# A graph kernel's last stage: quads taken in pairs, written out straight, with hand-overs a step apart

**Trace summary.** How to read it: one execution, slowest core, us unless ns; L and a number is a source line. 1 busy time by engine, 2 the same in 40 slices (tenths; PEclk the granted TensorE clock), 3 DMA queues, 4 the chain that set the end, 5 groups by cost and what they waited for, 6 DMA issues and landing times.

```text
span 1269.3 us, 23562 instructions
## 1 busy us (share of the span) xinstructions
PE 727.8 (57%) x2885; PEld 368.6 (29%) x2915; DVE 1143.2 (90%) x5751; ACT 1069.2 (84%) x4173; POOL 803.8 (63%) x788
## 2 busy tenths in 40 slices
PE   0766677666456666666666255655555555555551
PEld 0333333333222332322322032322333232232330
DVE  6999999999868888888887399999999999999993
ACT  1788888899569999999999378888888889988883
POOL 6777677760005555555555667777777777777634
PEclk9999999999869999999999567667676766768675
DMA  4688888887338878878787433343444444444420
GB/s 136 197 258 257 257 254 258 257 265 221 126 134 266 277 261 273 263 275 273 263 275 240 142 100 112 116 116 119 123 124 124 127 127 125 127 127 128 127 80 30
DMA packets 162495, 233.59 MB, mean 184 GB/s; under 512 B 22551, under 2 KB 102942, under 8 KB 162422
## 3 DMA queue, kind: packets, MB, share of 16 engines
q1 hardware_dynamic: 137334, 194.15, 47.2%
q0 software_dynamic: 25088, 38.81, 11.7%
HBM read 168.40 MB, written 77.09 MB: 193 GB/s over the span
## 4 chain that ended last, share of the span: by engine, by line
POOL 27%; ACT 21%; issue 19%; DVE 17%; DMA 7%; PE 6%; ACTq 1%; SPq 1%; DVEq 0%; POOLq 0%
POOL out_dram L474 15%; POOL gathered L435 12%; ACT work L1061 9%; DMA work<-in_x 6%; ACT ajunk L1038 6%; DVE work L507 4%; PE bank L1205 4%; ACT work L1092 2%; DVE junk L707 2%; DVE junk L695 2%; DVE work L685 1%; ACT work L1045 1%; PE bank L1206 1%; ACT work L1029 1%; ACT work L1028 1%
## 5 line engine op out<-in xcount | busy, mean ns | idle before, releaser
L435 POOL DMA_INDIRECT work<-in_x,xd_idx x196 | 195.5, 997 | 231.3 <-DVE work L802 184.4
L1205 PE MATMUL bank<-work,ident 128*128 128x512 f32 x392 | 235.2, 684 | 172.7 <-ACT work L1061 159.0
L435 POOL DMA_INDIRECT gathered<-node_rows,row_idx x196 | 213.0, 1087 | 68.2 <-issue 68.2
L474 POOL DMA_INDIRECT out_dram<-work,out_idx x196 | 194.2, 991 | 90.0 <-issue 57.3
L435 POOL DMA_INDIRECT gathered<-in_x,src_i x196 | 200.9, 1025 | 67.5 <-issue 60.9
L1038 ACT ACTIVATE ajunk<-bank 128x128 f32<-128x128 f32 x784 | 204.8, 290 | 29.4 <-ACT work L1029 15.5
L1061 ACT ACTIVATE work<-bank,work 128x128 f32<-128x128 f32 x784 | 223.9, 380 | 1.1 <-DVE work L653 0.4
L1303 PE MATMUL bank<-work,w2s 128*128 128x512 f32 x98 | 100.3, 1127 | 215.0 <-DVE work L956 215.0
L507 DVE BATCH_NORM_STATS2 work<-work 128x6 f32<-128x128 f32 x784 | 169.5, 278 | 12.0 <-DMA work<-in_x 10.9
L1038 ACT ACTIVATION_READ_ACCUMULATOR ajunk<-bank 128x1 f32 x784 | 173.4, 221 | 0.0
L1205 PEld LDWEIGHTS bank<-work,ident 128*128 128x128 f32 x392 | 63.7, 201 | 254.9 <-ACT work L1061 162.6
(11 more groups left out here) (208 smaller groups left out, 2085.8 us busy)
## 6 DMA issues: line engine op xcount, KB each, us to landing
work<-in_x SPq DMA_DIRECT2D x98, 512.0 KB
out_dram<-work SPq DMA_DIRECT2D x97, 512.0 KB
work<-in_src_flat SPq DMA_DIRECT2D x49, 256.0 KB, 5.4
work<-decay_flat SPq DMA_DIRECT2D x49, 256.0 KB
node_rows<-work SPq DMA_DIRECT2D x49, 256.0 KB
work<-in_weight_flat SPq DMA_DIRECT2D x49, 256.0 KB, 4.0
work<-cont_flat SPq DMA_DIRECT2D x49, 256.0 KB, 3.9
work<-in_attr SPq DMA_DIRECT2D x48, 256.0 KB, 2.9
```

The source lines that it names most:

```text
L435: nc.gpsimd.indirect_dma_start(dst, None, table, bass.IndirectOffsetOnAxis(ap=idx[:, t:t + 1], axis=0), bounds_check=bound, oob_is_err=Fal ...
L474: nc.gpsimd.indirect_dma_start(out, bass.IndirectOffsetOnAxis(ap=out_idx[:, t:t + 1], axis=0), o[s][:, j, :], None, bounds_check=last_node ...
L1205: mm(D[s][b][:, :], ident[:, :], xo[s][:, QUAD * b:QUAD * (b + 1), :], start=True, stop=False)
```

**Timings so far.**

| | value |
|---|---|
| time, median of 3 | 1270.79 us |
| the profiled execution: own time, span | 1271.13 us, 1269.3 us |
| busy, whole span | PE 57%, DVE 90%, ACT 84%, POOL 63% |
| 900 to 1100 us of the span, in the last stage | PE 110.36, DVE 199.35, ACT 179.31, POOL 154.71 us busy |
| granted TensorE clock there | 0.71 |
| 780 to 1220 us, the same stage | DVE busy 119.62 + 199.35 + 119.63 us |

**Task.**

```python
def reference(x, src, dst, attr, weight, W0, W1, b1, W2, b2, W3, b3):   # x: 100000 x 128, 25000 edges sorted by dst
    x = layernorm(x + attention_over_edges(x, src, dst, W0))             # first two stages
    bf = exp(-128 * (weight[:, None] - linspace(0, 1, 128)) ** 2)
    bf = ssp(bf @ W1 + b1)                                               # ssp(z) = softplus(z) - log 2
    bf = ssp(bf @ W2 + b2)
    msg = x[src] * attr * bf * smooth_cutoff(weight)[:, None]
    node = segment_prod(msg, dst, 100000)                                # product over the edges of a node
    return layernorm(x + ssp(node @ W3 + b3))
```

**Change tried.** The last stage is regrouped into steps of two quads (25 steps of a pair, the last with one quad, plus the lag), written out on every engine, with new orders on DVE, ACT, PE and SP. Statistics of a pair share their small operations; the scaling of gathered rows, two tiles of four on DVE before, is all on ACT; new rows are written over the loaded rows instead of into buffers of their own. A result of ACT is taken by DVE, and the other way round, in another part of the step or the next step. GpSimd issues a quad's scatter 14 loop turns after the turn that bears its number (5 before) and gathers 4 quads ahead of its turn (3 before).

```diff
+class Order:
+
+
+    def __init__(self, eng, sem):
+        self.eng, self.sem, self.n = eng, sem, 0
+
+    def add(self, ins):
+        self.n += 1
+        ins.then_inc(self.sem, 1)
+
+    def settle(self):
+
+        self.eng.wait_ge(self.sem, self.n)
...
-        wrow, attr_s, first_nodes, cont = take2(QE), take2(QUAD, F), take2(QUAD, F), take2(QE)
-        e0 = take(QE)
-        l1, l2, l3 = take(QE), take(QE), take(QE)
-        h1 = take(QE)
-        bf = take2(QE)
+        wrow, e0, attr_s = take2(QE), take2(QE), [take(QUAD, F) for _ in range(4)]
+        first_nodes, cont = [take(QUAD, F) for _ in range(4)], take2(QE)
+        h1, bf = take2(QE), [take(QE) for _ in range(4)]
         hn, hm = take2(QUAD, F), take2(QUAD, F)
         m, d0, d1 = take(QE), take(QE), take(QE)
...
+        prod, t_ = take2(QE), take2(QE)
...
-            return first_nodes[q] if isinstance(q, int) and q < 2 else G[:, bass.ds(QUAD * (q - 2), QUAD), :]
+            return first_nodes[q] if q < 4 else G[:, QUAD * (q - 4):QUAD * (q - 3), :]
...
+            def load_weights(q):
+                wait_past(sp, e0_ready, q - 1)
+                sp.dma_start(wrow[q % 2], weight_flat[bass.ds(q * QE, QE)].partition_broadcast(P)
+                             ).then_inc(wrow_in[q % 2], 16)
+
+            def load_nodes(q):
+                wait_past(sp, hn_ready, q - 3)
+                sp.dma_start(node_tiles(q), quad_rows(node_rows, q)).then_inc(ur_in[q % 4], 16)
+
+            def load_attr(q):
+                wait_past(sp, hm_ready, q - 3)
+                if q == NQ - 1:
 
                     whole, rest = divmod(E - q * QE, P)
                     for j in range(whole):
                         r = q * QE + j * P
-                        sp.dma_start(attr_s[slot][:, j, :], attr[r:r + P, :]).then_inc(attr_in[slot], 16)
+                        sp.dma_start(attr_s[q % 4][:, j, :], attr[r:r + P, :]).then_inc(attr_in[q % 4], 16)
                     if rest:
-                        sp.dma_start(attr_s[slot][0:rest, whole, :], attr[E - rest:E, :]).then_inc(attr_in[slot], 16)
+                        sp.dma_start(attr_s[q % 4][0:rest, whole, :], attr[E - rest:E, :]
+                                     ).then_inc(attr_in[q % 4], 16)
                 else:
...
+                    sp.dma_start(attr_s[q % 4], quad_rows(attr, q)).then_inc(attr_in[q % 4], 16)
+
+            def load_flags(q):
+                wait_past(sp, prod_ready, q - 1)
+                sp.dma_start(cont[q % 2], cont_flat[bass.ds(q * QE, QE)].partition_broadcast(P)
+                             ).then_inc(cont_in[q % 2], 16)
+
+            for p in range(NP + 2):
+                for q in quads(p - 2):
+                    load_flags(q)
+                for q in quads(p - 1):
+                    load_attr(q)
+                for q in quads(p):
+                    load_nodes(q)
+                for q in quads(p):
+                    load_weights(q)
...
+            LEAD = 4
+            LAG = 14
             for q in range(LEAD):
                 gather_rows(q)
...
+            for i in range(NQ + LAG):
+                if i >= LAG:
+                    scatter(i - LAG)
...
+            def modulate(q):
+
+                dve.wait_ge(hn_ready, q + 1)
+                dve.wait_ge(attr_in[q % 4], 16 * (q // 4 + (ATTR_LOADS if q == NQ - 1 else 1)))
+                wait_past(dve, m_T, q - 1)
+                v.tensor_tensor(hm[q % 2], hn[q % 2], attr_s[q % 4], ALU.mult).then_inc(hm_ready, 1)
+
+            def message(q):
+
+                dve.wait_ge(m_T, q + 1)
+                dve.wait_ge(bf_ready, q + 1)
+                v.scalar_tensor_tensor(m, bf[q % 4], kb2[:, :], MT[q % 2][:, :], ALU.add, ALU.mult).then_inc(m_ready, 1)
+
+            def factor(q):
+
+                dve.wait_ge(m_ready, q + 1)
+                dve.wait_ge(cont_in[q % 2], 16 * (q // 2 + 1))
+                mo.add(v.tensor_tensor(d0, m, cont[q % 2], ALU.mult))
+
+            def addend(q):
+                mo.settle()
+                mo.add(v.tensor_tensor(d1, m, d0, ALU.subtract))
+
+            def running_product(q):
+
+                mo.settle()
+                wait_past(dve, z3_done, q - 1)
+                if q:
+                    dve.wait_ge(prod_ready, q)
+                start = prod[1 - q % 2][:, QE - 1:QE] if q else 1.0
+                v.tensor_tensor_scan(prod[q % 2], d0, d1, start, ALU.mult, ALU.add).then_inc(prod_ready, 1)
+
+            def hidden(q):
+
+                dve.wait_ge(l1_ready, q + 1)
+                v.scalar_tensor_tensor(h1[q % 2], Z1[q % 2][:, :], nb1[:, :], h1[q % 2], ALU.max, ALU.add
+                                       ).then_inc(h1_ready, 1)
+
+            def filters(q):
+
+                dve.wait_ge(l2_ready, q + 1)
+                v.scalar_tensor_tensor(bf[q % 4], Z2[q % 2][:, :], nb2[:, :], bf[q % 4], ALU.max, ALU.add
+                                       ).then_inc(bf_ready, 1)
+
+            def soft_rows(q):
+
+                dve.wait_ge(l3_ready, q + 1)
+                v.scalar_tensor_tensor(t_[q % 2], Z3[q % 2][:, :], 0.0, t_[q % 2], ALU.max, ALU.add
+                                       ).then_inc(t_ready, 1)
+
+            def new_rows(q):
+
+                dve.wait_ge(t_ready, q + 1)
                 for j in range(QUAD):
...
+                    y_ = node_tiles(q)[:, j, :]
+                    ins = v.scalar_tensor_tensor(y_, y_, rnode[:, QUAD * q + j:QUAD * q + j + 1],
+                                                 t_[q % 2][:, j * P:(j + 1) * P], ALU.mult, ALU.add)
+                ins.then_inc(y_done, 1)
+
+            def new_stats(p, between):
+
+                s, n = p % 2, QUAD * len(quads(p))
+                wait_past(dve, yrs_ready, p - 1)
+                for q in quads(p):
+                    dve.wait_ge(y_done, q + 1)
+                    for j in range(QUAD):
+                        yo.add(v.bn_stats(yst[s][:, QUAD * (q % 2) + j, :], node_tiles(q)[:, j, :]))
+                between()
+                yo.settle()
+                variance(yo, yst[s][:, 0:n, :], *(x_[s][:, 0:n] for x_ in (ysm, ydf, yv2, ydd, yV)), yvar_ready,
+                         between)
+
+            def new_shift(p):
+
+                s, n = p % 2, QUAD * len(quads(p))
+                dve.wait_ge(yrs_ready, p + 1)
+                wait_past(dve, row_ready, 2 * p - 2)
+                v.scalar_tensor_tensor(ynm[s][:, 0:n], ysm[s][:, 0:n], -0.5, yrs[s][:, 0:n], ALU.mult, ALU.mult
+                                       ).then_inc(ynm_ready, 1)
+
+            def nothing_more():
+                pass
+
+            for p in range(NP + 5):
+                if quads(p - 4):
+                    new_shift(p - 4)
+                fill_in = [lambda q=q: filters(q) for q in quads(p - 2)]
+                fill_in += [lambda q=q: soft_rows(q) for q in quads(p - 3)]
+
+                def beside():
+                    if fill_in:
+                        fill_in.pop(0)()
+
+                if quads(p):
+                    row_stats(p, beside)
+                while fill_in:
+                    beside()
+                for q in quads(p - 2):
+                    message(q)
+                    factor(q)
+                    addend(q)
+                    running_product(q)
+                for q in quads(p - 1):
+                    hidden(q)
+                for q in quads(p - 3):
+                    new_rows(q)
+                for q in quads(p - 1):
+                    modulate(q)
+                if quads(p - 3):
+                    new_stats(p - 3, nothing_more)
+                if quads(p):
+                    norm_factors(p, nothing_more)
...
+            def log_terms(ls, zs, bias, done):
+                for l, z in zip(ls, zs):
+                    lo.add(a(l, z, ACT.Abs, bias=bias))
+                if ls:
+                    lo.settle()
+                for l in ls:
+                    lo.add(a(l, l, ACT.Exp, scale=-1.0))
+                if ls:
+                    lo.settle()
+                for l in ls:
+                    a(l, l, ACT.Ln, bias=one).then_inc(done, 1)
...
+            def scale_rows(p):
+                act.wait_ge(fac_ready, p + 1)
+                for q in quads(p):
+                    wait_past(act, hm_ready, q - 1)
                     for j in range(QUAD):
-                        ins = a(o[s4][:, j, :], y[s4][:, j, :], ACT.Identity, bias=ynm[s4][:, j:j + 1],
-                                scale=yrs[s4][:, j:j + 1])
+                        i = QUAD * (q % 2) + j
+                        ins = a(hn[q % 2][:, j, :], G[:, QUAD * q + j, :], ACT.Identity,
+                                bias=bnm[p % 2][:, i:i + 1], scale=brc[p % 2][:, i:i + 1])
+                    ins.then_inc(hn_ready, 1)
+
+            def hidden_terms(p):
+                for q in quads(p):
+                    act.wait_ge(z1_done, q + 1)
+                    wait_past(act, z2_done, q - 1)
```

(222 more changed lines are left out.)

178 lines of the change are left out of this document (23 added, 155 removed).

**Effect.** Slower: a run takes 3.3% more time than it did.

The changed kernel took 1315.6 us (median of 4 runs, 1314.06 to 1316.85) against 1272.57 us before on the same chip (median of 4, the three runs above and one more): the ratio is 1.0334, 95% interval 1.0296 to 1.0372. The profiled execution's span went from 1269.3 to 1314.9 us, 45.6 us more, and all but 0.7 us of it lies in the last stage: its first row statistics start at 714.1 us before and 714.8 us after, earlier than the "about 740 us" given above.

The account below looks back on a forecast made before the run. The prediction took a closed loop of waits through DVE, PE and ACT to bound the last stage: 23.5 us a pair, taken as 22.8. 24 pairs add some 29 us and the net drain about 6, giving 1306 us, between 1266 and 1338.

Parts of the forecast that it names:

- the ring: Last stage: DVE's opening wait for ACT's deviations closes a loop through Z2 behind Z3; 23.5 us a pair against 21.6 before.
- Direction: Whole kernel: slower, 1306 us; chances slower by over 1% 0.68, within 1% 0.18, faster by over 1% 0.14.
- Terms of the ring: From DVE's step start: second scan's end 12.9 us, Z3 2.3, two Z2 2.07 each, filter terms 3.7, deviations 0.5.
- the TensorE clock might rise in time: PE's longer burst in a pair step: a rising clock would remove up to 1.9 us of Z2; 22.8 us taken.
- Work without the ring: Pair step as pure work: DVE 20.3 us, ACT 20.9; 10.45 us a quad, gaining some 17 us over 49 quads.
- The deeper drain, net of a quicker start: Both ends of the last stage: the deeper drain, less the quicker start, adds about 6 us.
- steady stretch: Last stage's pair steps at 22.8 us: 24 pairs add some 29 us.
- limits neither outcome: GpSimd in the last stage: four gathers of 1.09 and four scatters of 0.99 us a quad limit neither side.
- the prediction's other side: Z2 results in time, ACT sets a pair at 20.9 us, drain free: about 1254 us; faster by over 1%, chance 0.14.

**Why the prediction was right, and where its sizes were off.**

The main cause of the slowdown is a ring of waits that the new orders close once in every pair of quads: VectorE opens its step with a shift that waits for ScalarE's last operation of the step before; that stands behind the filter terms, which wait for the second matrix product (Z2); and Z2 needs hidden rows that VectorE makes after two message chains, and stands behind the third product (Z3) on TensorE. The kernel that moves the one shift behind the row statistics, and nothing else, took 1275.2 us in place of 1315.6, and its step of a pair fell from 22.82 to 20.51 us. With the shift left where it was and Z2 put ahead of Z3 on TensorE, the kernel took 1295.4 us and the step 22.00: the ring shortens as well when another engine's part of it does. That the ring is the main cause is shown by these two.

- **Direction and ring.** The prediction forecast 1306 us, slower, because of this ring, and its path was the one that the trace shows.
- **Terms of the ring.** It put 12.9 us to the end of the second scan (a turn measured 13.1), 2.3 for Z3 (2.4), 4.1 for both Z2 (3.6), 3.7 for the filter terms with 0.5 for deviations (4.3 together), 23.5 in all, and took 22.8 us, because the TensorE clock might rise in time. It measured 22.82 on average. The clock did that in some turns. In one, after 11.6 us in which PE waited for the first scan, the granted clock stood at 0.50 (the 1.2 GHz level) in both Z3 and still at 0.52 from 1023.4 to 1027.2 us, over both Z2, which took 3.62 us; it was 0.93 while Z1 ran (1026.8 to 1028.6 us) and 1.00 (2.4 GHz) in the transpositions behind it, and the turn was 23.3 us. In the next turn it was 0.85 from 1046.8 to 1049.2 us, both Z2 took 2.27 us, and the turn was 22.0. The Trainium skill, "TensorE: Matmul & The Clock Gate", section "What's actually happening", says that the throttled clock is the default and activity releases it; by that rule, the trace agrees.
- **Work without the ring.** It put ACT's own work at 20.9 us a pair and DVE's at 20.3. With the shift moved, both engines are nearly full (ACT busy for 197.0 of 200 us, DVE for 195.6) and the pair takes 20.5 us, against 21.5 before. The pairing does save engine time, 1.0 us a pair, and the ring took back 2.3.
- **Drain and start, the mis-sized term.** "The deeper drain, net of a quicker start, about 6 us" came out at 18. The start, up to the row statistics of the ninth quad, took 11.6 us less; the end, from the row statistics of the last quad on, 29.5 us more (78.6 against 49.1). Four steps follow these in either kernel, but a step is now a pair's chain through three engines: 21.2, 17.8, 12.7 and 6.1 us. These 12 us more than forecast, with a steady stretch that lost 27 us (over 20 pairs) where 29 were forecast (over 24), make up the 10 us by which the forecast was low. Of the 29.5 us, 24.4 pass before the last row is ready, and they do not come from the ring: with the shift moved, the last row still came 60 us after the last quad's row statistics began, as in the changed kernel and against 35 before. The other 5.1 us are GpSimd's: with one scatter in four left out and the ring left closed, the end behind the last row was as short as before (13.6 and 13.9 us, against 19.0). No run made the drain itself less deep.
- **GpSimd, a wrong sentence without effect on the forecast.** The prediction said that GpSimd, with four gathers of 1.09 and four scatters of 0.99 us a quad (8.3 us), limits neither outcome. It left out the 0.30 us between transfers; with them it is 10.7 us, and GpSimd had no other idle time from 900 to 1100 us of the kernel before. In the changed kernel gathers grew to about 1.14 and scatters to 1.12 us, and its pace, gaps included and taken from the kernel with the shift moved, is 11.5 us a quad, as long as the changed kernel's own 11.4. For the changed kernel that cost nothing in the steady stretch: with an eighth of GpSimd's work left out, the pair step stayed at 22.84 us and the time fell only to 1310.4 us. But the prediction's other side, "ACT sets a pair at 20.9 us, and the time is about 1254 us", would not have come about: with the ring open the last row was ready 9 us earlier than in the kernel before (1246.2 against 1255.4 us), but GpSimd finished 17 us after it, and the time was 1275.2 us. With the ring open and a quarter of the scatters left out it was 1260.9 us.
- **The other rivals.** Neither the distance between gathers and scatters (1315.3 us with 8 turns in place of 14) nor the message chains that no longer run among other operations (unchanged in the kernel with the shift moved) explains the loss.
- **A second cut that cost time.** With the shift moved and, besides, the hidden rows put between the two message chains (and Z2 between the two Z3), the kernel took 1291.2 us, 16 more than with the shift alone. VectorE's row statistics then waited 0.9 to 1.7 us in a step (900 to 1100 us) for node rows that SyncE loads only after the second scan. That this order is the reason is read from the trace and was not tested.

**What to carry to other kernels.**

When two engines hand results to each other "a step apart", write down for each wait where in its own step the producer stands: a result made last in one step and wanted first in the next is no step apart at all, and if the way back to that producer runs through the same step, the sum of the way is the length of the step. Moving one cheap consumer away from the head of its engine's order cuts the ring; a second cut can bring out another wait (here, by the trace, for loads issued in order behind a flag load). Count an engine's pace with the gaps between its instructions, and look which engine would be next: here GpSimd stood 2.4 us a pair above the others' work and took over the end as soon as the ring was gone.

**What the runs showed of the hardware.**

Indirect transfers on GpSimd took 0.97 to 1.05 us each when they started while VectorE ran row statistics or read PSUM, and up to 1.76 us when they started inside a scan or a 512-column product of two SBUF operands (800 to 1200 us of the kernel after; 34 of them started inside a scan, 1.67 us at the median). In these rows of that kernel the third transfer starts 0.39 us into the scan of 1019.98 us:

```profile
1017.11 1.52 POOL L496 DMA_INDIRECT out_dram<-gathered,out_idx  x1 [0.30 <-issue]
1018.94 1.13 POOL L496 DMA_INDIRECT out_dram<-gathered,out_idx  x1 [0.30 <-issue]
1020.37 1.75 POOL L463 DMA_INDIRECT gathered<-node_rows,row_idx  x1 [0.30 <-issue]
1022.42 1.01 POOL L463 DMA_INDIRECT gathered<-node_rows,row_idx  x1 [0.31 <-issue]
```

In 800 to 1200 us of the kernel before, 37 of 299 transfers are longer than 1.2 us (1.29 to 1.34 us), always at the same place of the step, with 0.41 to 0.46 us left of the product. The duration goes with what is left of VectorE's instruction when the transfer starts: 0.28 us left and 1.13 us long (1018.94 us above), some 0.43 and 1.31 in the kernel before, 0.89 and 1.75. Longer transfers in the pair kernel fit its two unbroken message chains, but no run isolated that. The Trainium skill, "SBUF — State Buffer", section "Who interferes with whom", says that a VectorE instruction with two SBUF inputs contends with a GpSimd instruction that reads SBUF, and that the order of issue decides which of the two is held up; these transfers read their row indices from SBUF, and the rows above agree, with 0.1 to 0.8 us as the price. Beside VectorE's new rows, which read two SBUF operands but only 128 columns at a time, it is hardly seen: 17 transfers, 1.05 us at the median.
